# A second attention layer loaded beside the last expert tiles, reordered prologues, and low weight parts on GpSimd

### Which function is being tuned?

```python
x = x + L0_xattn(layernorm(x), ctx, ctx, mask)   # batch 16 x 256 tokens, 16 heads of 16, masked softmax
x = x + L0_ffn(layernorm(x))                     # 16 experts, the best 4 of each token, weighted by a softmax
x = x + L1_xattn(layernorm(x), ctx, ctx)         # 16 heads, attention across the batch at each position
x = x + L1_ffn(layernorm(x))                     # silu(x Wg^T) * (x Wu^T), times Wd^T

# attention: q, k, v = projections of x, ctx, ctx;  softmax(q k^T / 4) v;  output projection and bias
# expert:    gate, up = split(x Wgu + b);  ((clip(up) + 1) * gate * sigmoid(1.702 gate)) Wd + bd
```

### What was edited?

A new class `Ahead` holds the second layer's raw weights, biases, tables of slots and weights, three x units and two context units. They lie at the other end of SBUF, and the routed tiles' SyncE program loads them, a part with each of the last twelve tiles; all of them count on one semaphore. Layer two's prologue waits for that semaphore and issues those loads no more. The places of the prologues' operations are reordered on all engines, in both layers; the key and query rows of constants are loaded in two pieces, and the key and query biases apart from the others. GpSimd starts layer two with the gathers of unit 0 and makes the identity matrices behind them. The low parts of the first eight experts move from VectorE to GpSimd: ScalarE now also scales the raw weights in place, and GpSimd subtracts the high part. The blocks end without GpSimd's drain.

```diff
-            w_raw = sb("w_raw", [P, 8, D])
+            w_raw = ahead.w_raw
...
+        def wait_x(eng, n):
+            if n < X_BEFORE:
+                eng.wait_ge(ahead.loaded, Ahead.ALL)
+            else:
+                eng.wait_ge(x_loaded[n % 4], 32 * len([m for m in range(X_BEFORE, n + 1) if m % 4 == n % 4]))
...
-        with nc.Block() as block:
+        with nc.Block(no_gpsimd_drain=True) as block:
...
                     load_weight(WK)
                     load_ctx(sp, 0)
                     load_x(sp, 0)
+                    load_biases()
                     load_weight(WQ)
                     load_weight(WV)
-                    load_constants()
                     for i in range(2):
                         sp.dma_start(mraw[:, i], masks[i]).then_inc(masks_loaded, 16)
                     load_ctx(sp, 1)
                     load_x(sp, 1)
-                    load_rows()
+                    load_rows(0, 1, rows_loaded[0])
+                    load_constants()
                     load_weight(WO)
+                    sp.wait_ge(ks_set[0], 1)
+                    next_ctx(2)
+                    stack_keys(0)
+                    load_x(sp, 2)
+                    stack_queries(0)
                     sp.wait_ge(zeroed, 1)
                     sp.dma_start(route.table.rearrange("(p n) o -> p (n o)", p=P), pt[:].rearrange("p b q t -> p (b q t)")[:, 0:ROWS // P].bitcast(I32)).then_inc(table_set, 16)
-                    next_ctx(2)
-                    load_x(sp, 2)
-                    sp.wait_ge(ks_set[0], 1)
-                    stack_keys(0)
-                    stack_queries(0)
                     next_ctx(3)
+                    load_rows(1, KQ, rows_loaded[1])
                     stack_keys(1)
...
                 def first_added():
-                    sp.dma_start(slots[:].rearrange("p t k -> p (t k)"), slots_view).then_inc(tables_loaded, 16)
-                    sp.dma_start(wts[:].rearrange("p t k -> p (t k)"), weights_view).then_inc(tables_loaded, 16)
-                    load_weight(WK)
-                    load_ctx(sp, 0)
-                    load_x(sp, 0)
-                    load_weight(WV)
-                    load_weight(WQ)
-                    load_constants()
-                    load_rows()
-                    load_ctx(sp, 1)
-                    load_weight(WO)
+                    load_rows(0, 1, rows_loaded[0])
                     next_ctx(2)
                     sp.wait_ge(ks_set[0], 1)
                     stack_keys(0)
+                    next_ctx(3)
+                    load_rows(1, KQ, rows_loaded[1])
                     stack_keys(1)
-                    next_ctx(3)
-                    load_x(sp, 1)
+                    load_x(sp, 3)
+                    stack_queries(0)
                     sp.wait_ge(ks_set[1], 1)
                     stack_keys(2)
-                    stack_queries(0)
-                    load_x(sp, 2)
                     next_ctx(4)
+                    stack_queries(1)
+                    load_x(sp, 4)
                     stack_keys(3)
-                    stack_queries(1)
-                    load_x(sp, 3)
                     stack_maxima(0)
-                    load_x(sp, 4)
                     load_x(sp, 5)
                     stack_queries(2)
...
                 def first_added():
                     gather(0)
-                    gather(1, 0, 5)
+                    identities()
+                    gather(1, 0, 4)
                     factors(0)
-                    gather(1, 5, 8)
+                    gather(1, 4, 8)
                     gather(2, 0, 4)
...
+                def expert_low(e):
+                    pool.wait_ge(e_high, 4 * e + 4)
+                    for part, raw in zip((1, 3), route.raw_parts(e)):
+                        nc.gpsimd.tensor_tensor(route.part(e, part), raw, route.part(e, part - 1), ALU.subtract).then_inc(e_low, 1)
...
+                    if routing and 2 * u + 1 < EARLY:
+                        for e in (2 * u, 2 * u + 1):
+                            expert_low(e)
...
                     nc.scalar.activation(route.part(e, 0), gu, ACT.Copy, scale=EXPERT_SCALE).then_inc(e_high, 1)
                     nc.scalar.activation(route.part(e, 2), dn, ACT.Copy, scale=EXPERT_SCALE).then_inc(e_high, 1)
+                    for raw in (gu, dn):
+                        nc.scalar.activation(raw, raw, ACT.Copy, scale=EXPERT_SCALE).then_inc(e_high, 1)
...
                     key_high(0)
                     norm_high_part(0)
                     copy_values(0, ps_o[:, 1])
-                    weight_high(WO)
-                    normalize(1)
                     query_high(0)
                     key_high(1)
+                    normalize(1)
+                    weight_high(WO)
+                    copy_values(1, ps_o[:, 1])
+                    act.wait_ge(flagged, 2)
                     act.wait_ge(w_low, 4)
-                    act.wait_ge(flagged, 2)
                     for e in range(2):
                         route.load_expert(act, e, e_loaded[e])
                     norm_high_part(1)
...
                 def first_added():
                     context_high(0)
                     weight_high(WK)
+                    context_high(1)
                     weight_high(WV)
                     weight_high(WQ)
-                    context_high(1)
                     key_high(0)
                     copy_values(0, ps_o[:, 1])
                     weight_high(WO)
+                    copy_values(1, ps_o[:, 1])
+                    normalize(0)
+                    key_high(1)
+                    norm_high_part(0)
                     context_high(2)
-                    key_high(1)
-                    copy_values(1, ps_o[:, 1])
-                    context_high(3)
-                    normalize(0)
-                    norm_high_part(0)
                     query_high(0)
                     key_high(2)
                     copy_values(2, ps_o[:, 1])
+                    context_high(3)
                     normalize(1)
...
-                if adding:
-                    nc.vector.memset(ks[0:96, 2:4], 0.0).then_inc(ks_set[1], 1)
...
-                def expert_low(e):
-                    dve.wait_ge(e_high, 2 * e + 2)
-                    for part, raw in zip((1, 3), route.raw_parts(e)):
-                        nc.vector.scalar_tensor_tensor(route.part(e, part), raw, EXPERT_SCALE, route.part(e, part - 1), ALU.mult, ALU.subtract).then_inc(e_low, 1)
...
                 def first_routed():
                     statistics(0)
                     weight_low(WK, 1)
+                    query_bias()
                     weight_low(WQ, 2)
                     weight_low(WV, 3)
-                    value_bias()
-                    statistics(1)
                     key_low(0)
                     norm_low_part(0)
                     mask_bias()
-                    weight_low(WO, 4)
                     query_low(0)
+                    statistics(1)
                     mask_flag()
                     nc.vector.memset(ks[0:96, 2:4], 0.0).then_inc(ks_set[1], 1)
                     key_low(1)
-                    statistics(2)
                     for k in range(H):
                         maximum(0, k)
-                        if k == 1:
-                            output_bias()
-                        if k == 3:
+                        if k == 0:
+                            weight_low(WO, 4)
+                        if k == 2:
                             norm_low_part(1)
+                        if k == 4:
+                            statistics(2)
+                        if k == 5:
+                            value_bias()
                         if k == 7:
                             query_low(1)
                         if k == 9:
+                            output_bias()
+                        if k == 10:
                             statistics(3)
                         if k == 11:
...
-                    for e in range(2):
-                        expert_low(e)
 
                 def first_added():
+                    dve.wait_ge(ahead.loaded, Ahead.ALL)
                     context_low(0)
                     weight_low(WK, 1)
+                    query_bias()
+                    context_low(1)
                     weight_low(WV, 2)
                     weight_low(WQ, 3)
-                    context_low(1)
+                    key_low(0)
+                    nc.vector.memset(ks[0:96, 2:4], 0.0).then_inc(ks_set[1], 1)
+                    weight_low(WO, 4)
                     value_bias()
-                    key_low(0)
-                    weight_low(WO, 4)
-                    context_low(2)
-                    output_bias()
-                    key_low(1)
                     add_experts(0)
                     statistics(0)
-                    context_low(3)
+                    key_low(1)
+                    context_low(2)
                     norm_low_part(0)
```

(146 more changed lines are left out.)

18 lines of the change are left out of this document (9 added, 9 removed).

### Where does the old version spend its time?

The page is one execution under the profiler, slowest core; times in us unless marked ns, Lnnn a source line. Parts: engine busy times, 40 slices in busy tenths (PEclk is TensorE's granted clock), DMA queues, the critical chain, the costliest instruction groups (busy, mean ns, idle before and its releaser), DMA issues. The chain is left out here.

```text
span 1433.3 us, 34834 instructions
## 1 busy us (share of the span) xinstructions
PE 1134.3 (79%) x10915; PEld 857.6 (60%) x10916; DVE 1000.9 (70%) x2360; ACT 716.6 (50%) x1379; POOL 787.5 (55%) x901
## 2 busy tenths in 40 slices
PE   5786889989972089899999995455888888749997
PEld 3454666667641077789999994334666666525554
DVE  6877778888842189789888886466878887324452
ACT  3466566767670045445555552214656666524442
POOL 4213357576566456577777763457777760035553
PEclk9799999999995599999999997656999999979999
DMA  8264443332210245654433354553685542021221
GB/s 197 66 148 117 97 81 89 86 74 65 53 32 24 55 155 177 94 128 128 121 119 119 119 121 110 133 149 86 174 197 146 145 124 62 24 95 46 88 73 60
DMA packets 139478, 149.66 MB, mean 104 GB/s; under 512 B 39864, under 2 KB 114616, under 8 KB 139320
## 3 DMA queue, kind: packets, MB, share of 16 engines
q1 hardware_dynamic: 112624, 97.51, 24.7%
q0 software_dynamic: 17920, 37.84, 11.0%
q10 hardware_dynamic: 8800, 12.59, 3.4%
HBM read 83.90 MB, written 38.40 MB: 85 GB/s over the span
## 5 line engine op out<-in xcount | busy, mean ns | idle before, releaser
L567 ACT ACTIVATE l_pt<-l_ps_t 128x512 f32<-128x512 f32 (+1 forms) x512 | 244.7, 493 | 222.9 <-PE l_ps_t L1275 218.2
L908 DVE TENSOR_REDUCE l_mx<-l_ps_s 128x2 f32<-128x512 f32 (+1 forms) x512 | 275.9, 550 | 98.2 <-PE l_ps_s L1157 95.5
L1752 PE MATMUL cp_ps_g<-cp_xt,ro_wexp 128*128 128x256 f16 x1920 | 230.5, 278 | 9.3 <-ACT cp_xt L1682 8.2
L1752 PEld LDWEIGHTS cp_ps_g<-cp_xt,ro_wexp 128*128 x1920 | 187.4, 100 | 35.4 <-issue 11.0
L1588 POOL DMA_INDIRECT cp_rows<-moe_rows,cp_now x160 | 163.1, 1019 | 73.1 <-DVE cp_now L1641 33.8
L459 POOL DMA_INDIRECT l_picked<-expert_rows,l_slots x128 | 133.7, 1044 | 39.9 <-issue 39.0
L523 POOL DMA_INDIRECT row_tokens<-l_token_id,ro_pos x128 | 125.6, 981 | 42.1 <-issue 42.1
L1593 POOL TENSOR_TENSOR cp_a_lo<-cp_act_f,cp_a_hi 128x512 f16<-128x512 f32 x80 | 93.4, 1167 | 64.0 <-ACT cp_a_hi L1721 61.3
L1713 ACT ACTIVATE cp_sg<-cp_gate 128x512 f32<-128x512 f32 x80 | 50.4, 630 | 142.7 <-DVE cp_gate L1647 142.7
L1157 PE MATMUL l_ps_s<-ro_wexp 96*128 96x256 f16 x512 | 103.5, 286 | 21.3 <-issue 9.0
L1763 PE MATMUL cp_ps_y<-ro_wexp,cp_a_hi 128*128 x640 | 110.6, 275 | 3.0 <-POOL cp_a_lo L1593 2.4
(11 more groups left out here) (254 smaller groups left out, 2851.9 us busy)
## 6 DMA issues: line engine op xcount, KB each, us to landing
expert_rows<-cp_yout SPq DMA_DIRECT2D x80, 256.0 KB
l_cin<-in_ctxT SPq DMA_DIRECT2D x32, 256.0 KB, 4.1
x<-l_yout SPq DMA_DIRECT2D x64, 128.0 KB
ro_wexp<-l_nat SPq DMA_DIRECT2D x96, 64.0 KB
ro_wexp<-l_nat SPq DMA_DIRECT2D x48, 128.0 KB
l_ks<-l_nat SPq DMA_DIRECT2D x96, 64.0 KB
l_qs<-l_nat SPq DMA_DIRECT2D x48, 128.0 KB
ro_raw<-in_gate_up ACTq DMA_DIRECT2D x10, 512.0 KB, 6.4
```

Source lines behind the costliest of these rows:

```text
L567: nc.scalar.activation(pt[:, h % 8], ps_t[:, at % 2, :, 0:span], ACT.Exp).then_inc(exp_done, 1)
L908: nc.vector.reduce_max(mx[:, n % 2, :, 8 * (k % 2) + k // 2], ps_s[:, at % 2, :, 0:span], AX_X).then_inc(max_done, 1)
L1752: last = nc.tensor.matmul(ps_g[:, b, m], route.wexp[:, bass.ds(e, 1), cols:cols + P].rearrange("p o n -> p (o n)"), xt[:, b, part, c], sta ...
```

### How long did it take before?

| what | value |
|---|---|
| median of 3 runs (lowest to highest) | 1438.94 us (1435.9 to 1441.13) |
| the profiled execution: its own time, its span | 1435.12 us, 1433.3 us |
| busy share of the span: PE, DVE, ACT, POOL | 79%, 70%, 50%, 55% |
| mean granted TensorE clock | 0.917 |
| layer one's first steps, 110 to 200 us, busy of 90 us: PE, DVE, ACT, POOL | 74.50, 70.83, 56.79, 34.45 |
| layer two's prologue, 880 to 900 us, busy of 20 us: PE, DVE, ACT, POOL | 4.61, 9.78, 2.41, 12.84 |
| the same, 900 to 920 us | 8.07, 9.05, 4.61, 7.03 |
| the same, 920 to 940 us | 11.38, 9.22, 5.71, 11.55 |

### What happened to the run time?

Faster: a run takes 0.52% less time than it did.

The kernel after takes 1432.81 us (median of 20 runs, 1425.01 to 1442.73) beside 1441.05 us for the kernel before (20 runs). The ratio is 0.9948, 95% interval 0.9932 to 0.9964: about 7.5 us, or 0.52%. The profiled execution of the kernel before took 1435.12 us and that of the kernel after 1433.08 us; the pair of traces therefore shows where time moved, and the medians say how much.

What follows compares the result with a forecast made beforehand. The prediction took chains of short dependent steps where each attention layer fills, not a busy engine, as the bound. It summed 15 + 5 + 1 = 21 us off 1438.9, so 1418 us, range 1408 to 1431.

Steps and rivals of the forecast that it cites:

- 15 us in layer two's prologue: Layer two's prologue: first scores near 918 us, 19 earlier, of which 15 us counted after gathers of units 1 to 3 and maxima.
- 5 us in layer one's: Layer one's prologue: moving VectorE's 5.04 us wait for the second x unit behind unit 0's chain saves about 5 us.
- the missing drain: Block ends: ending blocks without the drain may give 1 us.
- the rows of unit 0 added near 898 us, limited by the gathers alone: Layer two's prologue: gathers start about 3.5 us earlier, eight at 0.97 us each issued by 895 us, added at 898.
- some of the gain at the first scores is given back: Layer two's prologue: gathers of units 1 to 3 and the maxima fill the rest, turning 19 us into 15.
- From adding to first scores: Layer two's prologue: about 20 us instead of 23.2, as query stacking no longer stands behind unit 2's keys.
- Low parts moving from VectorE to GpSimd: First eight experts: low parts leave VectorE (0.98 us each on average) but ScalarE's work doubles; counted as even.
- ScalarE's price: ScalarE's work on an expert doubles, 1.06 us more for the large part.
- The way to a slower kernel that the forecast named first: Layer one: ScalarE's doubled scaling stalls the exponentials some 12 us over eight experts; with later gathers about 1445 us; slower 0.03.
- The other half of it: Same slower case, layer two: GpSimd's later gathers hold the prologue at its old end.

### Why was the prediction wrong?

The forecast was 1418 us, in a range of 1408 to 1431, from 15 us in layer two's prologue, 5 us in layer one's and 1 us from the missing drain. The kernel took 1432.81 us, a ratio of 0.9948 (0.9932 to 0.9964), or about 7.5 us less than before. Layer two's prologue gave 0.2 us of its 15 at its first output (133.3 us after the last expert tile's output before, 133.1 after); in the traces the gain stands in layer one, whose last output came 6.7 us earlier.

**Main cause.** The change loads layer two's data early and also moves GpSimd's making of the identity matrices behind the eight gathers of unit 0. TensorE waits for those identities at the top of its program, although it first needs one at the first transposition, four projections later. Its first matmul so moved from 13.9 to 21.4 us after the last tile's output, with all its operands ready some 12 us earlier; the trace puts the 21.55 us of idle time to GpSimd's last `MEMSET`. With the wait moved to the first transposition the first matmul came at 8.9 us, the first output 4.2 us earlier, and the time was 1426.66 us (ratio 0.9905, 0.9869 to 0.9940); with the identities put back ahead of the gathers the output came 4.6 us earlier and the time was 1425.92 us (0.9902, 0.9866 to 0.9939). With the wait moved, but the same loads issued at layer two's start, the ratio was 0.9953 again (0.9930 to 0.9977). So the early loads are worth some 7 us beside loads at the start that everything waits for, and the reordered identities took about that much back. These intervals just overlap, so both sizes are known to some us only; the first outputs, 128.5 and 128.9 us without that early wait against 133.0 to 134.4 in three traces with it, are clear.

**The step that failed: the rows of unit 0 added near 898 us, limited by the gathers alone.** In the times of the kernel before, whose last tile's output came at 879.80 us, that is 18.2 us after this output. The rows had been added 34.1 us after it and now were 31.3 us after it: 2.8 us earlier instead of 15.9. Two terms were wrong.

The first is TensorE's wait on GpSimd, which the forecast left out as it followed the gathers and the loads. VectorE's list puts the low part of unit 0's keys, a memset of 3.47 us and two small splits ahead of the adding; the keys came from the late TensorE, at 900.73 us, and the adding at 906.99, although the eighth gather had been issued by 894.2. GpSimd worked its list in order: the memsets of the identities began at 894.17 us, at the end of the eighth gather (893.22 + 0.95). The Trainium skill (PSUM — Partial Sum Buffer, Engine vs sequencer instructions) states that GpSimd's queue is strictly first in, first out; the trace agrees.

The second is the size of the gathers. With the wait moved, the adding was released by the gathered rows and still came at 26.0 us instead of 18.2: the gathers started at 5.4 us (forecast 4.7), took 16.1 us to issue (forecast 10.5), as two of them held GpSimd for over 4 us, and the rows were there 4.4 us behind the last (forecast 3). The trace of the kernel before already had 13.2 us for the eight, with 4.46 us for the third. So of the 13.1 us missing at this adding the wait accounts for 5.3 and the gathers for 7.8, by the run with the moved wait; in the changed kernel itself the eight took 13.0 us, so the split holds to about 3 us. The 15 us were out of reach even with the wait moved: the first output then came 4.4 us earlier than before.

**A step right in size and not in its reason: some of the gain at the first scores is given back.** The forecast let 19 us at the first scores become 15 at the prologue's end, as the gathers of units 1 to 3 and the maxima would fill the rest. The first scores came 5.0 us earlier, counted from the last tile's output (57.2 and 52.2 us); at the first exponentials 0.9 us was left, and at the first output 0.2. The prologue behind the first adding is a chain of nearly constant steps: a unit's rows are added, its statistics go to GpSimd, and only behind its factors does GpSimd issue the rest of the next unit's gathers. In four kernels with the new order (as changed, with the wait moved, with the identities first, and with the loads at layer two's start) the addings of units 1 and 3 lie 35.5 to 35.8 us apart, and the first exponentials follow the fourth adding by 8.4 us. Before, these were 36.3 and 8.4. So the first adding decides, and of the 2.8 us that it gained, 2.5 went at once: from unit 0's to unit 1's adding it took 15.3 us before and 17.8 after. The gathers did not do this, as unit 1's adding started without idle time in VectorE's list. Most of it, 1.7 us, lies between the low part of unit 0's queries and that adding (1.6 us before, 3.3 after): the keys of unit 2, for which VectorE now waits, and the output bias stand there, and TensorE now projects these keys after unit 0's queries instead of ahead of them.

In sum, of the 14.8 us missing at layer two's first output 13.1 stand at the first adding, 0.9 between it and the first scores, and 0.8 behind them.

**The right steps.** From adding to first scores 20 us were estimated and 20.9 measured. Layer one's reordered prologue was to save about 5 us: its first scores came 6.8 us earlier, its first output 4.5. With that order alone put back the first output was at 103.60 us again, and the time 1436.55 us (ratio 0.9970). Low parts moving from VectorE to GpSimd were counted as even: with them moved back the ratio was 0.9955, which is not told apart from 0.9948. ScalarE's price was as read, 1.06 us for the large one of the two scalings added per expert; the large low part costs GpSimd 2.12 us where it cost VectorE 1.22, and the small one 1.15 where it cost 0.68. The way to a slower kernel that the forecast named first, exponentials of layer one stalled by that scaling, did not come: from the first to the sixteenth output layer one took 328.2 us before and 326.0 after. The other half of it, layer two's prologue held at its old end, did come, by TensorE's wait and not by later gathers.

The missing drain was put at 1 us, with no row behind it. From the last tile's output to VectorE's first instruction of layer two it took 4.9 us before (879.80 to 884.68) and 4.3 after (875.68 to 879.95); no run puts the drain back alone, so it is not shown that these 0.6 us are its doing.

**What stays open.** How the 7.5 us divide is not settled. By the medians some 3 us belong to layer one's order, with intervals that overlap, and the other 4 or so, which the kernel with that order back still has (ratio 0.9970, interval 0.9947 to 0.9994), to the low parts, the drain and layer two. In the traces layer one's last output came at 432.1 us before, at 431.9 with its order alone put back, at 429.4 with the low parts alone put back and at 425.4 as changed, so there the order looks like the whole 6.7 us and the low parts like 4 of them; single traces do not separate the two.

### What carries over to other kernels?

When a load is moved out of a prologue, list for each engine what its first instruction then waits for: the next gate may be a cheap constant whose place was harmless as long as the load came later. A wait belongs where its data is first used; TensorE's wait for an identity stands ahead of the first transposition, not at the top. And where a prologue is a chain of alternating steps between two engines, measure from the first link: time won in front of the chain lasts only if the first link itself moves. A run of issues is sized from its start and end in the trace, not from the length of one of them.

### What did the runs show of the hardware?

GpSimd's eight gathers of expert rows for layer two's unit 0 take longer to issue than 0.97 us each: they start 1.25 us apart, and in each of the seven traces one or two of them hold GpSimd for 2.8 to 4.5 us (4.25 us for the second one in the kernel after), so that the eight take 13.0 us there, 13.2 in the kernel before, and 16.1 with TensorE's wait moved to the first transposition, where a second one takes 4.06. All nine of these long gathers begin beside a stretch of VectorE's work without a break, a memset of 3.47 us and the splits behind it, and end 0.16 to 0.25 us behind the end of that stretch: with that wait moved the first at 883.80 us where VectorE stops at 883.58, the second at 891.92 where it stops at 891.76 (the gather just ahead of the first, beside the same memset, took its 0.96 us). That second stretch begins with the memset that the change moved behind unit 0's keys. That VectorE's work holds the gather is read from these nine; no run moves the memset alone, so it is not shown as the cause.

With the wait moved the last gather's record ends at 894.42 us and VectorE adds at 898.86, released by the DMA: the rows land over 4 us behind the record's end. The Trainium skill (Perfetto Trace Analysis, DMA Instruction — SWDGE (GPSIMD)) states that the profiled end of such an instruction is that of writing the descriptors, not of moving the data; the trace agrees.
